# First four heads' stacked queries and keys projected straight into their layout in fp32, normalisation shared by two engines, last weighing in halves

### What does this kernel compute?

```python
mod = (silu(c) @ wmod).reshape(8, 6, 1, 128)
sa, ca, ga, sb, cb, gb = mod[:, 0], mod[:, 1], mod[:, 2], mod[:, 3], mod[:, 4], mod[:, 5]
ga = (2 * (ga >= 0) - 1) * maximum(abs(ga), 0.25)      # the same for gb
h = layernorm(x) * (1 + ca) + sa
x = x + ga * (causal_attention(h, Wq, bq, Wk, bk, Wv, bv) @ Wo + bo)
f = layernorm(x) * (1 + cb) + sb
# inner block of layer 1
h = layernorm(f) * ln1_g + ln1_b
f = f + attention(split(h @ w_qkv + b_qkv)) @ w_o + b_o
h = layernorm(f) * ln2_g + ln2_b
topv, topi = top_k(h @ gate_w + gate_b, 2)
ew = sum(one_hot(topi, 8) * softmax(topv)[..., None], axis=1)
moe = sum over e of (relu(h @ W1[e] + b1[e]) @ W2[e] + b2[e]) * ew[:, e]
x = x + gb * (f + moe)
```

### What does the change do?

For heads 0 to 3 of each layer, the host lays out weight columns (`w_first`) so that one fp32 projection of queries and one of keys gives the 128-row layout directly, on top of a bias that a matmul with the identity has written first. ScalarE evicts the rounded tile, with a sign for each row, and VectorE makes the stack from the PSUM tile and that tile in one pass. The plain projections of queries and keys remain for heads 4 to 15, after the new ones, and their high and low parts become slots. The weights of these first projections are two more loads of 128 KB, ahead of `w_in[0]` and after `w_in[1]`.

Of each normalisation's two tiles VectorE makes the first and ScalarE the second (in the first normalisation, of the input, and in the later ones); the last one reads PSUM instead of the copy in SBUF. The last expert's weighing is done in two halves, and the addition of the seventh expert's share moves from GpSimd to VectorE. The slot lists and filler numbers are new.

```diff
-CLOCK = (13, 1, 5, 13, 74, 7, 14, 34, 16)
-PE_HOLD = ({3: 7, 6: 7, 7: 6, 10: 1, 38: 2, 42: 3, 45: 2, 49: 8, 50: 2},
-           {3: 15, 5: 13, 15: 10, 24: 1, 29: 3, 30: 2, 44: 10})
-TAIL = ((9, 3), (10, 1))
+CLOCK = (27, 1, 9, 1, 54, 9, 4, 20, 10)
+PE_HOLD = ({2: 7, 3: 7, 5: 3, 42: 2, 48: 11},
+           {2: 12, 5: 2, 15: 10, 30: 4, 39: 2, 44: 9})
+TAIL = ((10, 3), (11, 4))
+PE_ROWS = ({0: 0, 1: 1, 2: 2, 4: 3, 5: 4, 7: 5, 9: 6, 10: 7, 14: 8, 17: 9, 19: 10, 22: 11, 27: 12, 30: 13, 33: 14, 35: 15},
+           {0: 0, 1: 1, 2: 2, 4: 3, 6: 4, 7: 5, 9: 6, 12: 7, 14: 8, 15: 9, 18: 10, 20: 11, 25: 12, 26: 13, 31: 14, 33: 15})
+PE_PLACE = ({3: 1, 6: 2, 13: 3},
+            {3: 1, 5: 2, 10: 3})
+ACT_SLOTS = (34, 33)
+ACT_HIGH = ({0: 0, 1: 1},
+            {0: 0, 1: 1})
+ACT_V_OUT = ({2: 0},
+             {4: 0})
+ACT_STACK = ({3: 1, 5: 2, 13: 3},
+             {2: 1, 5: 2, 7: 3})
+ACT_SPLIT = ({4: 0, 8: 1, 15: 2, 24: 3},
+             {3: 0, 10: 1, 14: 2, 23: 3})
+ACT_SHIFT = ({6: 0, 11: 1, 20: 2, 27: 3},
+             {6: 0, 13: 1, 18: 2, 27: 3})
+DVE_SLOTS = (31, 26)
+DVE_LOW = ({0: 0, 2: 1},
+           {0: 0, 1: 1})
+DVE_STACK = ({5: 1, 7: 2, 12: 3},
+             {5: 1, 7: 2, 15: 3})
...
-C_COL, BQ, BK, BV, G1, B1, G2, B2, ONES, NV = 0, 1, 3, 5, 7, 8, 9, 10, 11, 12
+C_COL, BQ, BK, BV, G1, B1, G2, B2, ONES, BQ1, BK1, SIGN_Q, LOW_Q, SIGN_K, LOW_K, NV = 0, 1, 3, 5, 7, 8, 9, 10, 11, 12, 14, 16, 17, 18, 19, 20
...
+        second = sb("second", [P, C])
+        w_first = [ew_bc[:, L, :] for L in range(2)]
+        first_high = {"q": h3_high, "k": h3_low}
+        first_bank = {"q": col_bank[0], "k": col_bank[1]}
         wo_bank = q_bank
+        h3_bank = (k_bank, turn_bank)
...
             sp.dma_start(wmod[:, 0:2 * C], io["L0_wmod"][:, 0:2 * C]).then_inc(wmod_in[0], 16)
+            sp.dma_start(w_first[0], io["w_first"][0]).then_inc(w_first_landed[0], 16)
             sp.dma_start(w_in[0][:, :], io["w_in0"]).then_inc(w_in_landed[0], 16)
             sp.dma_start(w_in[1][:, :], io["L0_ffn_w_qkv"]).then_inc(w_in_landed[1], 16)
+            sp.dma_start(w_first[1], io["w_first"][1]).then_inc(w_first_landed[1], 16)
...
             pool.wait_ge(b2_done, 1)
             pool.wait_ge(acc_done, E - 3)
             pool.tensor_tensor(moe_b2[:, :], moe[:, :], b2_sum[:, :], ALU.add).then_inc(moe_b2_done, 1)
-            pool.wait_ge(moe_b2_done, 1)
-            pool.wait_ge(weighted_done, E - 1)
-            pool.tensor_tensor(moe_b2[:, :], moe_b2[:, :], weighted[:, E - 2, :], ALU.add).then_inc(moe_b2_done, 1)
...
+            def normalize_second(n):
+                act.wait_ge(rstd_done, n + 1)
+                act.wait_ge(second_centred, max(n, 1))
+                act.activation(xn[n][:, 1, :], second[:, :], ACT.Copy, scale=rstd[:, n, 1:2]).then_inc(norm_done[1], 1)
             for k, name in enumerate(COPIES_OF):
                 if k == PLACED_FIRST:
                     rstd_of(0)
+                    normalize_second(0)
...
-            def highs_out(L):
-                act.wait_ge(q_full, L + 1)
-                act.activation(parts["q_high"][:, :], q_bank[:, 0:T], ACT.Identity, bias=cols[:, BQ + L:BQ + L + 1]).then_inc(q_high, 1)
-                act.wait_ge(k_full, L + 1)
-                act.activation(parts["k_high"][:, :], k_bank[:, 0:T], ACT.Identity, bias=cols[:, BK + L:BK + L + 1]).then_inc(k_high, 1)
+            def first_highs(L):
+                for a, sign in (("q", SIGN_Q), ("k", SIGN_K)):
+                    act.wait_ge(first_full[a], L + 1)
+                    act.activation(first_high[a][:, :], first_bank[a][:, 0:T], ACT.Copy,
+                                   scale=cols[:, sign:sign + 1]).then_inc(first_high_done[a], 1)
+            def high_out(L, n):
+                full, bank_, bias, name, high = ((q_full, q_bank, BQ, "q_high", q_high), (k_full, k_bank, BK, "k_high", k_high))[n]
+                act.wait_ge(full, L + 1)
+                act.activation(parts[name][:, :], bank_[:, 0:T], ACT.Identity, bias=cols[:, bias + L:bias + L + 1]).then_inc(high, 1)
             def k_stack_out(L, g):
-                act.wait_ge(k_placed, L * GROUPS + g + 1)
+                act.wait_ge(k_placed, L * (GROUPS - 1) + g)
                 act.activation(k_stack[L][:, g, :], k_bank[:, 0:T], ACT.Identity, bias=cols[:, ONES:ONES + 1]).then_inc(k_stacked, 1)
...
             def attention(L):
                 hT_out(L)
-                highs_out(L)
+                first_highs(L)
                 for slot in range(ACT_SLOTS[L]):
-                    if slot in ACT_V_OUT[L]:
+                    if slot in ACT_HIGH[L]:
+                        high_out(L, ACT_HIGH[L][slot])
+                    elif slot in ACT_V_OUT[L]:
                         v_out(L)
                     elif slot in ACT_STACK[L]:
                         k_stack_out(L, ACT_STACK[L][slot])
...
-                    act.wait_ge(aggr_done, 4 * NT)
+                    act.wait_ge(norm_done[0], 3)
                 act.activation((x1, xf2)[L][:, :, :].rearrange("p t c -> p (t c)"), wo_bank[:, 0:T],
                                ACT.Copy).then_inc((x1_done, xf2_done)[L], 1)
                 rstd_of(1 + 2 * L)
+                if L == 1:
+                    normalize_second(3)
                 sum_out(L)
                 if L == 0:
                     rstd_of(2)
+                    normalize_second(2)
             act.wait_ge(xT_full, 2 * NT + 1)
-            act.activation(h3_high[:, :], k_bank[:, 0:T], ACT.Identity, bias=cols[:, B2:B2 + 1],
+            act.activation(h3_high[:, :], h3_bank[0][:, 0:T], ACT.Identity, bias=cols[:, B2:B2 + 1],
                            scale=cols[:, G2:G2 + 1]).then_inc(h3_high_done, 1)
...
-            def normalize(n, src):
-                dve.wait_ge(aggr_done, n * NT + NT)
+            def centre_second(n, src):
+                dve.tensor_scalar(second[:, :], src[:, 1, :], mean_var[:, n, 1, 0:1], None, ALU.subtract).then_inc(second_centred, 1)
+            def normalize_first(n, src):
                 dve.wait_ge(rstd_done, n + 1)
-                for t in range(NT):
-                    dve.tensor_scalar(xn[n][:, t, :], src[:, t, :], mean_var[:, n, t, 0:1], rstd[:, n, t:t + 1],
-                                      ALU.subtract, ALU.mult).then_inc(norm_done, 1)
+                dve.tensor_scalar(xn[n][:, 0, :], src[:, 0, :], mean_var[:, n, 0, 0:1], rstd[:, n, 0:1],
+                                  ALU.subtract, ALU.mult).then_inc(norm_done[0], 1)
...
-            def lows_out(L):
-                for a, (bank_, bias, high, low) in {"q": (q_bank, BQ, q_high, q_low), "k": (k_bank, BK, k_high, k_low)}.items():
-                    dve.wait_ge(high, L + 1)
-                    dve.scalar_tensor_tensor(out=parts[f"{a}_low"][:, :], in0=bank_[:, 0:T], scalar=cols[:, bias + L:bias + L + 1],
-                                             in1=parts[f"{a}_high"][:, :], op0=ALU.add, op1=ALU.subtract).then_inc(low, 1)
+            def first_stacks(L):
+                for a, stack_, low, done in (("q", q_stack, LOW_Q, q_stacked), ("k", k_stack, LOW_K, k_stacked)):
+                    dve.wait_ge(first_high_done[a], L + 1)
+                    dve.scalar_tensor_tensor(out=stack_[L][:, 0, :], in0=first_bank[a][:, 0:T], scalar=cols[:, low:low + 1],
+                                             in1=first_high[a][:, :], op0=ALU.mult, op1=ALU.add).then_inc(done, 1)
+            def low_out(L, n):
+                a, bank_, bias, high, low = (("q", q_bank, BQ, q_high, q_low), ("k", k_bank, BK, k_high, k_low))[n]
+                dve.wait_ge(high, L + 1)
+                dve.scalar_tensor_tensor(out=parts[f"{a}_low"][:, :], in0=bank_[:, 0:T], scalar=cols[:, bias + L:bias + L + 1],
+                                         in1=parts[f"{a}_high"][:, :], op0=ALU.add, op1=ALU.subtract).then_inc(low, 1)
             def q_stack_out(L, g):
-                dve.wait_ge(q_placed, L * GROUPS + g + 1)
+                dve.wait_ge(q_placed, L * (GROUPS - 1) + g)
                 dve.tensor_copy(q_stack[L][:, g, :], q_bank[:, 0:T]).then_inc(q_stacked, 1)
...
-                lows_out(L)
+                first_stacks(L)
                 for slot in range(DVE_SLOTS[L]):
-                    if slot in DVE_STACK[L]:
+                    if slot in DVE_LOW[L]:
+                        low_out(L, DVE_LOW[L][slot])
+                    elif slot in DVE_STACK[L]:
                         q_stack_out(L, DVE_STACK[L][slot])
...
             norm_stats(2, f)
-            normalize(2, f)
+            centre_second(2, f)
+            normalize_first(2, f)
             attention(1)
             dve.wait_ge(wo_full, 2)
             norm_stats(3, sum_v)
-            dve.wait_ge(xf2_done, 1)
-            normalize(3, xf2)
+            centre_second(3, sum_v)
+            normalize_first(3, sum_v)
             dve.wait_ge(xT_full, 2 * NT + 2)
```

(141 more changed lines are left out.)

### What did one profiled run look like?

How to read it: one execution, slowest core, us unless ns; L and a number is a source line. 1 busy time by engine, 2 the same in 40 slices (tenths; PEclk the granted TensorE clock), 3 DMA queues, 4 the chain that set the end, 5 groups by cost and what they waited for, 6 DMA issues and landing times.

```text
span 111.6 us, 2087 instructions; the slowest of 8 cores (109.8 to 111.6 us)
## 1 busy us (share of the span) xinstructions
PE 102.1 (91%) x739; PEld 73.4 (66%) x739; DVE 62.0 (56%) x179; ACT 56.9 (51%) x139; POOL 54.5 (49%) x64
## 2 busy tenths in 40 slices
PE   5199899999999899989999999978999999999981
PEld 1176666767666464565767756544888999999870
DVE  6633367565631529346878280424379956677551
ACT  5523310648475313341365987422396888777700
POOL 6280199942322510599999999960320002420430
PEclk9999999999999999999999999999999999999999
DMA  3797952360000000003250000000000000000001
GB/s 74 153 116 251 351 241 68 129 179 12 0 0 9 0 0 0 3 0 109 85 188 0 0 0 6 0 0 0 0 0 6 3 0 0 0 0 9 0 0 47
DMA packets 3051, 5.68 MB, mean 51 GB/s; under 512 B 592, under 2 KB 1888, under 8 KB 3040
## 3 DMA queue, kind: packets, MB, share of 16 engines
q1 hardware_dynamic: 2752, 5.46, 17.1%
q10 hardware_dynamic: 288, 0.09, 0.3%
HBM read 5.41 MB, written 0.13 MB: 50 GB/s over the span
## 4 chain that ended last, share of the span: by engine, by line
PE 78%; DVE 7%; ACT 5%; issue 3%; DMA 3%; POOLq 1%; DVEq 0%; ACTq 0%
PE bank L818 12%; PE bank L1049 8%; PE bank L1092 8%; PE bank L955 7%; PE bank L863 4%; PE bank L893 4%; PE bank L912 3%; PE bank L896 3%; DMA x_in<-in_x 3%; PE bank L928 2%; PE bank L892 2%; PE bank L907 2%; PE bank L931 2%; PE bank L967 2%; PE bank L894 2%
## 5 line engine op out<-in xcount | busy, mean ns | idle before, releaser
L818 PE MATMUL bank<-warm 128*128 128x512 bf16 (+3 forms) x87 | 22.3, 368 | 1.2 <-DVE warm L571 1.1
L471 ACT ACTIVATE probs<-bank 128x384 f32<-128x384 f32 (+1 forms) x32 | 16.4, 542 | 7.2 <-PE bank L929 5.4
L324 POOL TENSOR_TENSOR W_low<-W,W_high 128x1024 fp32r<-128x1024 f32 x8 | 18.9, 2360 | 0.6
L321 POOL TENSOR_TENSOR W_high<-W,one 128x1024 fp32r<-128x1024 f32 x8 | 15.1, 1892 | 5.0 <-DMA W<-in_experts 5.0
L540 ACT ACTIVATE probs<-bank,cols 128x256 f32<-128x256 f32 x32 | 13.3, 467 | 4.9 <-PE bank L1049 4.9
L761 DVE TENSOR_TENSOR k_stack<-probs,q_stack 128x512 fp32r<-128x512 f32 x16 | 11.7, 736 | 5.6 <-ACT q_stack L547 5.4
L818 PEld LDWEIGHTS bank<-warm 128*128 128x128 bf16 x87 | 8.4, 104 | 8.7 <-issue 1.5
L660 DVE TENSOR_REDUCE peak<-bank 128x2 f32<-128x512 f32 x16 | 10.4, 687 | 5.1 <-PE bank L897 4.9
L1092 PE MATMUL bank<-q_stack,W_high 128*128 128x256 f32 x32 | 9.8, 307 | 0.1
L1049 PE MATMUL bank<-h_high,W_high 128*128 128x256 f32 x32 | 9.4, 296 | 0.0
L1092 PE MATMUL bank<-q_stack,W_low 128*128 128x256 f32 x32 | 9.0, 282 | 0.0
(11 more groups left out here) (186 smaller groups left out, 243.3 us busy)
## 6 DMA issues: line engine op xcount, KB each, us to landing
W<-in_experts SPq DMA_DIRECT2D x8, 512.0 KB, 6.1
wmod<-in_L_wmod SPq DMA_DIRECT2D x1, 256.0 KB, 4.6
w_in<-in_w_in SPq DMA_DIRECT2D x1, 192.0 KB, 3.8
w_in<-in_L_ffn_w_qkv SPq DMA_DIRECT2D x1, 192.0 KB, 6.6
rows_bc<-in_rows SPq DMA_DIRECT2D x1, 132.0 KB, 5.7
x_in<-in_x SPq DMA_DIRECT2D x1, 128.0 KB, 3.1
wmod<-in_L_wmod SPq DMA_DIRECT2D x1, 128.0 KB, 3.8
w_out<-in_L_attn_Wo SPq DMA_DIRECT2D x1, 64.0 KB, 4.4
```

The source lines that it names most:

```text
L321: pool.tensor_tensor(W_parts[0][:, e, :], W[:, e % W_RING, :], one[:, 0:1].to_broadcast([P, WIDE]), ALU.mult).then_inc(w_high, 1)
L324: pool.tensor_tensor(W_parts[1][:, e, :], W[:, e % W_RING, :], W_parts[0][:, e, :], ALU.subtract).then_inc(w_low, 1)
L471: act.activation(p[:, 0:width], col_bank[n % 2][:, 0:width], ACT.Exp, scale=SCALE).then_inc(cols_free, 1)
L818: pe.matmul(ps[:, 0:P * m], warm[:, :], warm[:, None, :].to_broadcast([P, m, P]), start=True, stop=True)
```

### What were the times without the change?

| what | value |
| --- | --- |
| time, median of 3 | 113.55 us (113.47 to 113.6) |
| the profiled execution's own time | 113.41 us |
| its span, slowest core | 111.6 us (cores 109.8 to 111.6) |
| TensorE busy, matmuls | 102.1 us (91%), fillers 22.3 us of it |
| VectorE, ScalarE, GpSimd busy | 62.0, 56.9, 54.5 us |
| share of the chain that ended last | TensorE 78%, VectorE 7%, ScalarE 5%, issue 3%, DMA 3% |
| mean granted TensorE clock | 1.0 on all eight cores |

### What was expected?

TensorE's chain carries 78% of the span, but each attention layer starts with a serial relay that fillers only cover. Gains sum to 4.85 us, less 1.0 given back in the attention bodies: net 3.85, so 109.7 us, range 108.4 to 111.6.

### Did it help?

The edit saved 2.9% of the run time.

The changed kernel takes 110.28 us (110.15 to 110.30 in the comparison) against 113.51 us (the median of four), a ratio of 0.9714 with a 95% interval of 0.9694 to 0.9733, so 3.2 us less. A fourth execution, in the slower state in which a core's granted clock falls for a time, took 114.73 us, with core 5 at a mean clock of 0.94 and a span of 113.0 us, and is not compared. The slowest core's span went from 111.6 to 108.1 us.

What follows compares the result with a forecast made beforehand.

Steps and rivals of the forecast that it cites:

- Layer 1's relay shorter by 1.5 us, and 0.25 from the shared tile: Layer 1's start: without placing and two evictions, scores begin near 49.0, 1.5 us earlier; the tile ScalarE normalises gives 0.25 more.
- Layer 0's relay shorter by 2.7 us, less 0.7 for two bias matmuls: 2.0 net: Layer 0's start: scores near 10.6 instead of 13.32, 2.7 us, less 0.7 for bias matmuls ahead of the transposes.
- Shorter fillers return little, as they mostly fill waits: TensorE's fillers: shortening them was to return little time, since they mostly cover waits; no separate gain was counted.
- 1.0 us given back in the attention bodies: Attention bodies: 1.0 us lost as parts for heads 4 to 15 come later and VectorE does low parts between row maxima.
- Last normalisation 0.6 us, end 0.5 us: No SBUF copy on the path and tiles side by side, 0.6 us; VectorE addition and last weighing overlapped by halves, 0.5.
- The strongest way to a slower kernel: Inside a body, fewer fillers let the clock gate drop TensorE to its lower level, about 115 us; chance of slower 0.08.

### Why was the prediction right, and where one of its terms was not?

The forecast was 109.7 us, range 108.4 to 111.6, from 113.55; the kernel took 110.28. Direction and range held; that the total came so close is in part luck, as two errors of about 1 us cancel.

The main cause of the 3.2 us: each attention layer starts with a serial relay (projection, two evictions, placing, another eviction), and the change shortens it. In layer 1 the scores now follow 2.59 us behind the projection instead of 3.80, and with only the filler numbers changed it is still 3.78, so these 1.21 us belong to the direct projection and the order of work that comes with it. In layer 0 the way from the modulation matmuls to the scores is 0.85 us shorter on the slowest cores, and there much of it is owed to fewer filler blocks ahead of the placing. With the opening filler set equal, the whole change is worth 2.43 us (13 blocks: 113.66 to 111.23) or 2.50 us (35 blocks: 111.27 to 108.77). Of this 0.8 to 1.0 us is the shared normalisations and the new end: the kernel with these two parts put back took 111.28 us. The rest of the 3.2 us, about 0.8 by the times, comes from the opening filler, which the same edit raised from 13 to 27 blocks; less than half of that is seen in the spans, and the remainder is unexplained.

Point by point:

- **Layer 1's relay shorter by 1.5 us, and 0.25 from the shared tile.** Measured 1.21 and 0.19. The mechanism was right. The missing 0.3 us is TensorE's own list: the stack of keys was done at 47.38, and the value projection and a filler of four blocks that had moved into the gap held TensorE until the scores' start at 47.81, where the forecast had counted 0.17 us. That a shorter filler there would give the time back was not tried.
- **Layer 0's relay shorter by 2.7 us, less 0.7 for two bias matmuls: 2.0 net.** This is the mis-sized term. Between the modulation matmuls and the scores only 0.85 us were gained on the slowest cores (8.03 to 7.18). The relay itself shrank by 2.82 us (5.78 to 2.96), but the bias matmuls cost 1.71 us and not 0.7, as they ran at TensorE's lower level; on a core that was already at the higher one they cost 0.9. The two do not simply add up: with the bias matmuls left out, the projections behind them ran at the lower level instead (2.02 us instead of 1.56, then 1.06 instead of 0.59 on the slowest core), and the scores started 0.36 us sooner on that core, 0.85 by the median of the late cores. The step that failed was to cost each piece at a fixed length while the clock was rising under it.
- **Shorter fillers return little, as they mostly fill waits.** That does not hold at the start of layer 0. There the old kernel's 13 blocks outlasted the wait at the lower level: the last low part was done at 10.64 and the placing began at 11.48. With only the filler numbers changed, and so one block in their place, a core whose projection started at the same 7.54 had its scores at 12.34 instead of 13.32. So about 1.0 of the 2.82 us is not the direct projection's. Over the cores that open at the lower level, modulation to scores takes 6.91 to 7.31 us with the new filler numbers alone and 6.50 to 7.18 with the whole change.
- **1.0 us given back in the attention bodies.** On balance nothing was given back. The bodies take 26.81 and 26.80 us in layer 0, 23.69 and 23.72 in layer 1, with fewer filler blocks in them (30 and 39 instead of 38 and 54). With the new filler numbers alone, layer 0's body took 26.52 us on a core that kept its clock, so that, as an estimate from these two, the later low parts and the moved slots cost some 0.3 us, and the shorter fillers paid for it. This error and that on layer 0's start (0.85 measured against 2.0) nearly cancel, which is the luck in the total.
- **Last normalisation 0.6 us, end 0.5 us.** Measured 0.50 and 0.35 in the stages, and 0.8 to 1.0 together with the earlier shared tiles in the kernel with these parts put back. At the end the products of the last weighing now start 0.46 us behind its first half (104.61 to 105.07), right behind the four products of the running sum; before it was 0.81 us (107.79 to 108.60), as those waited for GpSimd.
- **The strongest way to a slower kernel, a clock that falls because of fewer fillers.** In the executions compared the granted clock was 0.998 or more on every core. In the one that took 114.73 us, a single core's mean was 0.94, close to the 115 us of the forecast; no trace shows where it fell or why. The danger is also larger than I had it: the kernel before with only the new filler numbers took 137.39 us, the granted clock of its slowest core at 0.50 from 21 us to the end of attention 0. What keeps most executions of the changed kernel clear of it was not isolated.
- **The opening filler.** The prediction did not count it. With 35 blocks instead of 27 the changed kernel takes 108.77 us, and the old kernel with 35 instead of 13 gains 2.4 us, as much as all the rest of the change.

The page "TensorE: Matmul & The Clock Gate" of the Trainium skill says in "What's actually happening" that the array starts at its lower rate, that activity releases it, and that the point of the rise varies from run to run. The trace agrees that the start is at the lower rate, and shows a point of rise that varies from core to core: within one execution of the changed kernel, the same bias matmuls took 1.03 us on three cores and 1.91 on five. The spans of core 5 in the three executions compared, 105.8, 108.2 and 106.3 us, fit one that varies from run to run. The same page ("HAM oscillation — how this bites in real kernels") speaks of a fall of the clock that comes with idle gaps of the engine. In the run with only the filler numbers the clock fell with TensorE busy for 1.96 of the 2.00 us before, so here the measurement differs from that reading.

### What carries over to other kernels?

Look at the first ten microseconds of every core, not only of the slowest. If the same matmuls take 1.0 us on one core and 1.9 on another, the kernel's time hangs on when the clock rises, and a few more filler blocks ahead of the first real work can be worth as much as a rebuilt stage: 2.4 us here, for one changed number. Where a serial relay of matmul and eviction starts a stage, fold the layout into the weights, but count the work that you move into the gap, since TensorE's list then sets the start; and look first whether a filler inside the relay outlasts the wait that it is to cover, as 1.0 us of layer 0's relay was that. And never carry filler numbers from one order of work to another without measuring: with the same numbers one kernel took 110.28 us, and the other lost 24 us.

### What did the runs show of the hardware?

- The granted clock of the profile reads 1.00 in the first 8 us on all cores, while durations differ by a factor of 1.9 (1.91 against 1.03 us for the same four fp32 instructions). In the opening the level has to be read from durations; later in the kernel the column showed the fall to 0.50 plainly.
- Taking work away from the stretch in which the clock rises gives only part of it back: 1.71 us of matmuls removed, 0.36 us gained on the slowest core and 0.85 by the median of the late cores, since what follows runs at the lower level instead.
- The same filler can be free at one level and in the way at the other: 13 blocks ahead of the placing cost about 1.0 us where TensorE was at its lower level (1.40 us for the blocks), and nothing where it was at the higher one (3.93 against 3.90 us from the projection to the scores).
- TensorE's clock can fall to its lower level while the engine is busy nearly without a break. In the kernel before, with 38 and 54 filler blocks in the bodies, TensorE was busy 2.00 of 2.00 us from 13 to 21 us and the clock stayed at 1.00; with the new numbers it was busy 1.94 and 1.96 on core 4 and fell. The busy share does not tell the two apart: core 0 of the same execution was busy 1.90 and 2.00 and kept its clock then, and the changed kernel was busy 1.98 and 2.00 and kept it too. Which difference decided was not tried.
